# Half-spectra stored and loaded over other partitions, four load buffers in two stages, and the last stage's first tiles loaded earlier

**Profile.** The page is one execution under the profiler, slowest core; times in us unless marked ns, Lnnn a source line. Parts: engine busy times, 40 slices in busy tenths (PEclk is TensorE's granted clock), DMA queues, the critical chain, the costliest instruction groups (busy, mean ns, idle before and its releaser), DMA issues. The chain is left out here.

```text
span 2206.7 us, 104291 instructions
## 1 busy us (share of the span) xinstructions
PE 1670.4 (76%) x43034; PEld 1405.6 (64%) x43034; DVE 1320.3 (60%) x2716; ACT 1073.1 (49%) x2322; POOL 581.1 (26%) x631
## 2 busy tenths in 40 slices
PE   5788244444588499673699999998898799996775
PEld 1687244334488399563466666687686699995665
DVE  3345644435488577798444444464454588884988
ACT  6333344535344266696244444433444355553665
POOL 0255200000000399100344444302010255551110
PEclk9899578787799799897799999999999799997999
DMA  9576699999599488200000000020839333333997
GB/s 381 159 223 212 201 331 315 310 313 303 224 362 365 147 256 247 100 0 0 2 0 0 0 0 0 1 69 29 220 100 251 97 133 133 133 124 134 410 381 303
DMA packets 172710, 384.56 MB, mean 174 GB/s; under 512 B 16224, under 2 KB 102496, under 8 KB 170208
## 3 DMA queue, kind: packets, MB, share of 16 engines
q1 hardware_dynamic: 106080, 274.41, 38.3%
q10 hardware_dynamic: 61952, 92.42, 12.2%
q0 software_dynamic: 4608, 16.78, 1.9%
HBM read 261.52 MB, written 122.03 MB: 174 GB/s over the span
## 5 line engine op out<-in xcount | busy, mean ns | idle before, releaser
L667 PE MATMUL bank<-s_mov,s_w 128*32 128x32 f32 x8320 | 142.2, 241 | 203.3 <-DMA s_w<-in_w 194.8
L1453 DVE COPY s_hx<-bank 128x512 f32<-128x512 f32 x264 | 170.1, 686 | 201.7 <-PE bank L1401 201.7
L667 PEld LDWEIGHTS bank<-s_mov,s_w 128*32 128x32 f32 x8320 | 130.0, 137 | 215.7 <-DMA s_w<-in_w 206.6
L1453 ACT COPY s_hx<-bank 128x512 f32<-128x512 f32 x264 | 141.8, 589 | 196.0 <-PE bank L1401 196.0
L1401 PE MATMUL bank<-s_diag,s_col 32*32 32x256 f32 x8448 | 199.9, 390 | 17.6 <-POOL s_diag L1374 8.1
L1657 PE MATMUL bank<-cst,s_chunk 128*64 128x128 f32 x1536 | 203.9, 291 | 12.0 <-POOL s_chunk L1720 6.4
L1658 PE MATMUL bank<-cst,s_chunk 128*64 128x128 f32 x1536 | 203.9, 291 | 0.0
L1657 PEld LDWEIGHTS bank<-cst,s_chunk 128*64 128x64 f32 x1536 | 189.7, 190 | 21.6 <-POOL s_chunk L1720 6.8
L1658 PEld LDWEIGHTS bank<-cst,s_chunk 128*64 128x64 f32 x1536 | 189.6, 190 | 0.0
L1667 PE MATMUL bank<-cst,s_half 128*128 128x128 f32 x1024 | 128.8, 279 | 41.7 <-ACT s_half L1675 41.7
L1401 PEld LDWEIGHTS bank<-s_diag,s_col 32*32 32x32 f32 x8448 | 111.5, 103 | 74.1 <-issue 48.8
(11 more groups left out here) (374 smaller groups left out, 3954.4 us busy)
## 6 DMA issues: line engine op xcount, KB each, us to landing
s_w<-in_w SPq DMA_DIRECT2D x80, 832.0 KB, 18.8
s_x<-in_x SPq DMA_DIRECT2D x96, 512.0 KB, 6.0
s_x<-x_d SPq DMA_DIRECT2D x64, 512.0 KB, 5.2
s_y<-y_d SPq DMA_DIRECT2D x64, 512.0 KB, 4.5
s_raw<-xs_d SPq DMA_DIRECT2D x32, 520.0 KB, 13.7
ds_d<-s_d POOLq DMA_DIRECT2D x32, 512.0 KB, 11.4
s_d<-ds_d SPq DMA_DIRECT2D x32, 512.0 KB, 6.3
x_d<-s_x ACTq DMA_DIRECT2D x32, 512.0 KB, 6.9
```

Source lines behind the costliest of these rows:

```text
L667: last = nc.tensor.matmul(ps[g][32 * q:32 * q + 32, 32 * jj:32 * jj + 32], wv[:, j, q, :], mcol[:, q, j, :], start=True, stop=True, tile_p ...
L1453: op(hx5[:, b0:b0 + 2, :, r, :], ps[bank][:, :].rearrange("p (b n c) -> p b n c", b=2, n=8)).then_inc(bank_sb[bank], 1)
```

**Starting point.**

- time: 2194.45 us, median of 3 (2192.07 to 2204.52)
- profiled execution: 2208.42 us, span 2206.7 us, granted clock 0.911
- busy, share of the span: PE 76%, PEld 64%, DVE 60%, ACT 49%, POOL 26%
- DMA: 384.56 MB, mean 174 GB/s
- weights `s_w<-in_w`: 80 loads of 832.0 KB, 18.8 us from issue to landing
- half-spectra `s_raw<-xs_d`: 32 loads of 520.0 KB, 13.7 us
- half-spectra `xs_d<-s_spec`: 128 + 128 stores of 65.0 KB, 2.7 us (SyncE), 3.5 us (ScalarE)
- mixed spectra `ds_d<-s_d`: 32 stores of 512.0 KB, 11.4 us
- return, 610 to 700 us: DMA share 0.99, 362 GB/s; PE busy 79.22 us, DVE 76.76 us
- last stage, 2060 to 2200 us: DMA share 0.95, 369 GB/s; PE busy 100.50 us, DVE 122.03 us

**Reference program.**

```
x = x + L0(gn(x))        # L0: spectral convolution, 32 -> 32 channels, all frequencies
x = x + L1(gn(x))        # L1: attention block on spectra

L0: out = irfft2(einsum('bixy,ioxy->boxy', rfft2(x), weight))
L1: xn = inorm(xa);  k, q, v = spectral conv + pointwise skip of xn   # 32 heads
    p = softmax(q k / sqrt(64*64));  av = p v over the 32 tokens
    a = inorm(proj(av) + xa);  m = gelu(inorm(conv0(an)) + skip), an = inorm(a)
    m = inorm(conv1(m)) + skip;  out = inorm(m) + a
```

**Patch.**

- `xs_d` is laid out anew, by row of the spectrum first. A store covers both real and imaginary part of 64 partitions (two stores of 130 KB a channel and queue, where there were four of 65 KB). A load fills all 128 partitions at once, each with four pieces of 2,080 bytes, where two loads filled 64 each, with one piece of 8,320 bytes a partition.
- The return and the mixing of the images load into four buffers, where they had two.
- In the attention stage one small product comes after a first part of the products that stood behind it.
- The stage before the last loads the last stage's first four tiles of `x1` and first two of `y` into free space.

```diff
-    xs_d = nc.dram_tensor("xs_d", (2, N // 8, 2, T, 4, B, NF), F32).ap()
+    xs_d = nc.dram_tensor("xs_d", (N // 2, 2, 2, T, B, NF), F32).ap()
...
                 for par in range(2):
                     p = slice(64 * par, 64 * par + 64)
-                    for c in range(2):
-                        eng.dma_start(xs_d[f, :, c, bass.ds(4 * i + n, 1), :, 4 * par:4 * par + 4, :].rearrange("n o q b j -> n (o q) (b j)"),
-                                      spec[n][p, (2 * f + c) * 2 * ND:(2 * f + c + 1) * 2 * ND]).then_inc(stored[n], 16)
+                    eng.dma_start(xs_d[:, f, :, bass.ds(4 * i + n, 1), 4 * par:4 * par + 4, :].rearrange("s c t b j -> s (t c) (b j)"),
+                                  spec[n][p, f * 4 * ND:(f + 1) * 4 * ND].rearrange("p (c n) -> p c n", c=2)).then_inc(stored[n], 16)
...
                     def load_x(n, u):
-                        for f in range(2):
-                            sp.dma_start(raw[u][64 * f:64 * f + 64, :],
-                                         xs_d[f, bass.ds(n, 1), :, :, :, :, :].rearrange("o c t q b j -> (o c t) (q b j)")).then_inc(x_in[u], 16)
+                        sp.dma_start(rv[u].rearrange("p q b j -> p q (b j)"),
+                                     xs_d[bass.ds(4 * n, SLOTS), :, :, :, :, :].rearrange("s f c t b j -> (f c t) s (b j)")).then_inc(x_in[u], 16)
...
-            xin = [sb(f"s3_x{u}", CW) for u in range(2)]
-            sp_in = [sb(f"s3_d{u}", CW) for u in range(2)]
+            xin = [sb(f"s3_x{n}", CW) for n in range(4)]
+            sp_in = [sb(f"s3_d{n}", CW) for n in range(4)]
...
+                    for n in range(4):
+                        load(0, n)
+                    with sp.Fori(1, T // 4) as i:
+                        for n in range(4):
+                            sp.wait_ge(*now(col_ps[1], 2 * i - 2 + n // 2, n % 2))
+                            sp.wait_ge(*now(added[1], 2 * i - 2 + n // 2, n % 2))
+                            load(i, n)
...
-                    pe.wait_ge(r_spread, 2)
-                    nc.tensor.matmul(ps[0][:, 0:NIMG], K("ones"), r_diag[:, :], start=True, stop=True).then_inc(r_ps, 1)
...
                     for gb in range(2):
-                        for f in EARLY:
+                        for f in EARLY[:8]:
+                            common_part(gb, f, U3)
+                    pe.wait_ge(r_spread, 2)
+                    nc.tensor.matmul(ps[0][:, 0:NIMG], K("ones"), r_diag[:, :], start=True, stop=True).then_inc(r_ps, 1)
+                    for gb in range(2):
+                        for f in EARLY[8:]:
                             common_part(gb, f, U3)
...
-            g_in_t = [scratch[:, u * CW:(u + 1) * CW] for u in range(2)]
+            g_in_t = [scratch[:, n * CW:(n + 1) * CW] for n in range(4)]
...
-                            load_g(act, g, k + 2, u)
+                            load_g(act, g, k + 4, n)
...
+        ahead = {"x": [scratch[:, n * CW:(n + 1) * CW] for n in range(4)], "y": [scratch[:, n * CW:(n + 1) * CW] for n in range(4, 6)]}
...
+                    load(0)
+                    load(1)
+                    for name, src in (("x", x1_d), ("y", y_d)):
+                        for n, tile in enumerate(ahead[name]):
+                            sp.dma_start(tile, src[n, :, :]).then_inc(s11_in[name][n], 16)
+                    with sp.Fori(2, NT) as i:
+                        load(i)
```

More of the change, by code:

```diff
@@ L433, in build @@
             g2 = K("g2").rearrange("w (c j) -> w c j", c=2)
-            x_in, stored, row_ps = sem("s1_x_in", 4), sem("s1_stored", 4, 128), sem("s1_row_ps", 2, 1)
+            x_in, stored, row_ps = sem("s1_x_in", 4), sem("s1_stored", 4, 64), sem("s1_row_ps", 2, 1)
             row_act, row_dve, row_dc = sem("s1_row_act", 2, 1), sem("s1_row_dve", 2, 1), sem("s1_row_dc", 2)
@@ L463, in _ @@
                     for n in range(4):
-                        sp.wait_ge(stored[n], done(stored, T // 4, 128))
+                        sp.wait_ge(stored[n], done(stored, T // 4, 64))
                 @block.gpsimd
@@ L570, in turn @@
                                 rows(2 * i + (n + 1) // 2, (n + 1) % 2)
-                            dve.wait_ge(stored[n], 128 * i + begins(stored))
+                            dve.wait_ge(stored[n], 64 * i + begins(stored))
                             for h in range(2):
@@ L674, in make @@
                     if g == 0:
-                        eng.wait_ge(*now(x_in, i, u, 32))
+                        eng.wait_ge(*now(x_in, i, u, 16))
                     eng.wait_ge(group_ps[g], 2 * i + u + begins(group_ps))
@@ L782, in build @@
             grp, tmp = sb("s3_grp", 512), sb("s3_tmp", 256)
-            x_in, d_in, stored = sem("s3_x_in", 2), sem("s3_d_in", 2), sem("s3_stored", 2, 16)
+            x_in, d_in, stored = sem("s3_x_in", 4), sem("s3_d_in", 4), sem("s3_stored", 2, 16)
             col_ps, col_sb, row_ps, added = ([sem(f"s3_{n}{h}_", 2, 1) for h in range(2)] for n in ("col_ps", "col_sb", "row_ps", "added"))
@@ L789, in _, with load @@
                 def _(sp):
[L790 to L804, removed]
+                    def load(i, n):
+                        sp.dma_start(sp_in[n][:, :], ds_d[:, bass.ds(4 * i + n, 1), :, :].rearrange("s o b n -> s (o b n)")).then_inc(d_in[n], 16)
+                        sp.dma_start(xin[n][:, :], laid_channel(x, 4 * i + n)).then_inc(x_in[n], 16)
+                    for n in range(4):
[5 more added lines that the diff above has]
+                            load(i, n)
                 @block.gpsimd
@@ L811, in _, with cols @@
                 def _(pe):
-                    def cols(i, u):
-                        pe.wait_ge(*now(d_in, i, u, 16))
+                    def cols(i, n):
+                        u = n % 2
+                        pe.wait_ge(d_in[n], 16 * (i + 1))
                         for h in range(2):
-                            pe.wait_ge(*prev2(col_sb[h], i, u))
+                            pe.wait_ge(*prev2(col_sb[h], 2 * i + n // 2, u))
                             for k in range(4):
-                                last = nc.tensor.matmul(ps[2 * u + h][:, k * N:(k + 1) * N], sp_in[u][:, (4 * h + k) * N:(4 * h + k + 1) * N],
+                                last = nc.tensor.matmul(ps[2 * u + h][:, k * N:(k + 1) * N], sp_in[n][:, (4 * h + k) * N:(4 * h + k + 1) * N],
                                                         K("fold"), start=True, stop=True)
@@ L822, in turn @@
                     def turn(i, last_turn):
-                        for u in range(2):
-                            if not (last_turn and u):
-                                cols(i + u, 1 - u)
+                        for n in range(4):
+                            u, half_turn = n % 2, 2 * i + n // 2
+                            if not (last_turn and n == 3):
+                                cols(i + (n + 1) // 4, (n + 1) % 4)
                             for h in range(2):
-                                pe.wait_ge(*now(col_sb[h], i, u))
-                                pe.wait_ge(*prev2(added[h], i, u))
+                                pe.wait_ge(*now(col_sb[h], half_turn, u))
+                                pe.wait_ge(*prev2(added[h], half_turn, u))
                                 for k in range(4):
@@ L833, in _ @@
                     cols(0, 0)
-                    with pe.Fori(0, T // 2 - 1) as i:
+                    with pe.Fori(0, T // 4 - 1) as i:
                         turn(i, False)
-                    turn(T // 2 - 1, True)
+                    turn(T // 4 - 1, True)
                     for h in range(2):
@@ L878, in _ @@
                     dve.wait_ge(zeroed, 2)
-                    with dve.Fori(0, T // 2) as i:
-                        for u in range(2):
-                            dve.wait_ge(*now(x_in, i, u, 16))
+                    with dve.Fori(0, T // 4) as quad:
+                        for n in range(4):
+                            i, u = 2 * quad + n // 2, n % 2
+                            dve.wait_ge(x_in[n], 16 * (quad + 1))
                             dve.wait_ge(*prev2(stored, i, u, 16))
@@ L885, in _ @@
                                 nc.vector.tensor_tensor(x1[u][:, 512 * h:512 * h + 512], ps[4 + 2 * u + h][:, :],
-                                                        xin[u][:, 512 * h:512 * h + 512], ALU.add).then_inc(added[h][u], 1)
+                                                        xin[n][:, 512 * h:512 * h + 512], ALU.add).then_inc(added[h][u], 1)
                             for h in range(2):
@@ L1679, in sb @@
                 return st.enter_context(nc.sbuf_tensor(name, [P, cols], F32))
-            g_in_t = [scratch[:, u * CW:(u + 1) * CW] for u in range(2)]
-            y = [scratch[:, (2 + u) * CW:(3 + u) * CW] for u in range(2)]
-            sq = scratch[:, 4 * CW:5 * CW]
+            g_in_t = [scratch[:, n * CW:(n + 1) * CW] for n in range(4)]
+            y = [scratch[:, (4 + u) * CW:(5 + u) * CW] for u in range(2)]
```

(41 more changed lines are left out.)

**Outcome.** Change in run time: -4.3%.

The kernel takes 2108.45 us (median of 4, 2104.10 to 2111.57) against 2199.24 us for the kernel before (median of 4 with the repeat). The ratio is 0.9568, 95% interval 0.9524 to 0.9611: about 91 us faster.

A forecast was written before the change was run, and what follows sets the result against it. Two stages before the attention were taken to set the time, with half-spectra moving through DRAM: ScalarE's issues paced the first transform, half-partition loads slowed the mixing. Savings of 27, 37, 8, 4 and 2 us made 78: 2116 us, range 2065 to 2165.

The forecast's parts named there:

- The reading that the loads over 64 partitions are what is slow: Mixing: spectra loads over 64 partitions estimated at 180 GB/s; over 128 at 294 GB/s, saving 2.3 us a step, 37 us.
- the reference rate: Mixing: weights and results taken at 369 GB/s, 14.4 us of a 20.3 us step, leaving 5.9 us for the spectra.
- the sum: Prediction's arithmetic: 5.7 us a channel in the first transform, 20.3 us a step in the mixing; 78 us saved together.
- Issues on ScalarE paced the first transform: First transform: four store issues take 2.71 us a channel; two should save 0.85 us a channel, 27 us.
- the limit that the forecast named as the next: First transform: after ScalarE's issues, TensorE limits, busy 112.61 us for 28 channels, 4.0 us each.
- the fear that a store with twice the pieces costs twice as much: First transform: an issue with twice the pieces might cost twice as much; part of the slower case, chance 0.07.
- Four for the images: Image mixing: TensorE waits 12.1 us for its loads; four buffers should hide about 8 us.
- Four for the return: Return from the mixing: DMA share already 0.99, so deeper buffers give some 4 us.
- The early loads of the last stage: Last stage, held by VectorE: its first loads fall into its setup, gain 2 us.
- The moved product in the attention: Attention stage: the moved product was counted as nothing.
- The way to slower: Slow weights, spectra 2 us a step more, doubled issue cost: 32 us lost against 14, about 2212 us; chance 0.07.

**Why the prediction was right, and where its terms were off.**

**Forecast and outcome.** 2116 us was forecast, 2065 to 2165; it is 2108 us. Direction and place were right, while the terms were sized less well: their sum was 78 us, the traces show 103, the medians 91. That the total came so near is in part luck: the mixing was counted 22 to 35 us too low, while the first transform, the return and the last stage were together counted 11 us too high, and the forecast started from 2194.45 us, 5 us under the median with the repeat.

**The main cause: loads over half the partitions.** The kernel is faster mainly because the half-spectra are loaded over 128 partitions at once and no longer over 64. The mixing was forecast to gain 37 us and gained 72 in the traces (340.0 to 268.2 us). The reading that the loads over 64 partitions are what is slow held. With everything else equal and pieces of 8,320 bytes, the mixing took 262.8 us when a load covered all 128 partitions and 328.0 us when two loads covered 64 each; the whole kernel went from 2125.33 to 2190.07 us. With pieces of 2,080 bytes and two loads a step either way, the mixing took 266.3 us over 128 partitions and 308.3 us over 64, and the kernel 2103.88 and 2163.17 us. So the medians put the gain at 59 to 65 us; the 72 us come from an execution of before that lies 9 us above its median. In slices of 2 us the stretches with half loads run at 170 to 280 GB/s with the DMA engines fully busy, and the rest at about 420.

The Trainium skill states this: in "SBUF — State Buffer", section "Door 1: The DMA port swizzle", partitions 0 to 63 reach only 8 of the 16 ports, and a transfer over them moves 196 GB/s where one over 128 moves 328 GB/s at 1 MiB. By that rule, as an estimate from its 8 of 16 ports, the half loads should run at about half the rate, and the trace agrees, with 181 to 280 GB/s against about 420. The same page, under "Can I just issue two DMAs to hit both halves?", says that two such transfers serialize; the trace agrees, as the two loads stood next to each other in the queue and the stretch stayed at half rate.

**The step that failed was the reference rate.** The gain in the mixing was worked out from two rates: 369 GB/s, the mean of 250 to 270 us, as what full loads reach, and 294 GB/s, from the first transform, for the new loads. Both were too low, which made the gain too small by 22 to 35 us. The 20 us hold the effect themselves. The DMA view of that window before, in slices of 0.5 us:

```profile
GB/s 250 250 250 150 200 220 233 213 213 386 413 426 399 413 413 399 426 426 426 399 426 399 426 432 399 386 413 429 413 399 426 426 426 426 426 419 399 399 399 386
```

The first nine slices are the half loads at the start of the stage, the rest run at about 410 GB/s. At 411 GB/s, the mean after, weights and results (5.31 MB a step) take 12.9 us instead of 14.4, so of a step's 20.3 us the spectra (1.06 MB) had cost 7.4 us instead of the 5.9 us of the sum; and they now take 2.6 us instead of 3.6. That is 4.8 us a step, and 16 steps make an estimated 77 us against the 72 of the traces. The 294 GB/s came from a stage in which half the bytes are stores from 64 partitions.

**Issues on ScalarE paced the first transform.** Forecast 27 us, measured 24.5 (173.2 to 148.7 us). With four stores a channel put back on each queue, the stage took 169.2 us. The sum took 5.7 us a channel, from a window that ran to 250 us while the stage's last product ends at 222.9; over the 20 channels from 100.08 to 193.76 us the pace was 4.7 us. It is now 3.9 us, and TensorE, the limit that the forecast named as the next, is busy 76.19 of 77.73 us. Four issues take 2.71 us of ScalarE and two take 1.41, so the fear that a store with twice the pieces costs twice as much did not come true. The rest, some 4 us, goes with the order of the rows in DRAM: with four stores and four rows side by side the stage took 172.6 to 174.2 us in three traces.

**Buffers.** Four for the images were counted at 8 us and gave 11.3; with two put back the stage took 171.2 us against 158.6 to 162.6. ScalarE now waits there 32.5 us for the stores of `y`; what a faster store would give was not tried. Four for the return were counted at 4 us and gave 0.2 (167.5 and 167.3 us): the DMA share from 610 to 700 us was already 0.99 before, and the stage moves 301 GB/s in both traces.

**The early loads of the last stage** were counted at 2 us and show no gain. The stage's second round of loads starts 30 us after the first with them and without (2038.32 - 2008.30 us before, 1932.46 - 1902.26 us after), so the loading of the first tiles did not hold it. The whole stage takes 192.0 to 201.2 us in the seven traces with early loads, and 198.4 in the one before. The moved product in the attention shows no effect either: from the first store of `u_d` to the first load of it the stretch is 538.5 us before and 539.5 after. No run took out either of the two alone.

**The way to slower.** The forecast named a way to a slower kernel, which needed the weights as the slow part of the mixing and small pieces that cost 2 us more a step. The DMA engines moved about 420 GB/s whenever no half load was under way, and small pieces cost 3 to 5 us in the whole stage, against a single trace.

**What to carry to other kernels.**

When the DMA engines are full and the rate is low, look at the rate in slices of one or two microseconds before averaging: the stretches at half the rate show which transfer is the slow one, and what the others reach. To cover all 128 partitions in one transfer can be worth as much as moving fewer bytes; here it gave 65 us for the same bytes, while deeper buffers in a stage already at a share of 0.99 gave nothing. On an engine that both computes and issues, count the issues (0.7 us each here) as its work.

**What the runs showed that I had not expected.**

- Piece length matters little: on 128 partitions one trace with pieces of 8,320 bytes was slightly better than four with 2,080 (262.8 against 266.3 to 268.2 us). On 64 partitions single traces show the opposite (328.0 against 308.3 us), but once the slower first transform of the one is taken off, the medians of these two kernels leave some 4 us for it, less than their spread.
- The kernels with half loads vary more from one execution to the next: over 27 us in the two runs that split the load by partitions, and over 32 us in 13 executions of the kernel before. The five kernels whose loads cover 128 partitions vary over 1 to 13 us. Why was not tried.
- Issuing a store of 130 KB in 128 pieces costs as much as one of 65 KB in 64, about 0.7 us.
